# Loading v for the convolution by whole rows of all 64 images

### Which function is being tuned?

```python
# x: (64, 14, 14, 512), normalized; Wu, Wv: (512, 1024); Wo: (1024, 512)
u = silu(x @ Wu + bu)
v = silu(x @ Wv + bv)                       # (64, 14, 14, 1024)
a = rel_mlp(positions)                      # (27, 27, 1024), scaled by 0.999 ** distance
y[b, i, j, c] = sum over k, l of v[b, k, l, c] * a[i - k, j - l, c]
x = x + (u * y @ Wo + bo)
t = tokens(x)
x = t + haar_ffn(layernorm(t))              # four fc products and a gelu
```

### What does the change do?

The loads of v for all groups but the first are cut another way. Before, one load took one of the 14 rows of positions for about a third of the images (22, 21 or 21), and a sixth of the buffer was 7 such loads. After, one load takes one row for all 64 images, and the six slots of a group carry 3, 2, 2, 3, 2 and 2 loads. The first group, which is loaded while v is still being made, keeps its cut. GpSimd clears vB in two halves instead of six pieces, and the first load waits for the clearing of its half. The counts that TensorE waits for follow.

```diff
--- before.py
+++ after.py
@@ -56,9 +56,8 @@
 AR = 4
 A_SECTIONS = 4
 VC = P
-V_PIECES = 6
+V_SLOTS = ((0, 0, 3), (0, 3, 5), (0, 5, 7), (1, 0, 3), (1, 3, 5), (1, 5, 7))
 FIRST_PIECES = (0, 20, 40, 58, IMAGES)
-MORE_PIECES = (0, 22, 43, IMAGES)
 TROWS = ROWS_HALF + SIDE
 PAD = 16
 VP = ROWS_HALF * PAD
@@ -671,6 +670,14 @@
         q.dma_start(env.v[s][p * PAD:p * PAD + SIDE, kh, b0:b1, :], src).then_inc(env.v_loaded[s], 16)
 
 
+def load_rows(q, env, j, s, kh, p0, p1):
+
+    for p in range(p0, p1):
+        row = (kh * ROWS_HALF + p) * SIDE
+        src = env.v_dram[bass.ds(2 * j + s, 1), row:row + SIDE, 0:IMAGES, :].rearrange("o q b c -> (o q) b c")
+        q.dma_start(env.v[s][p * PAD:p * PAD + SIDE, kh], src).then_inc(env.v_loaded[s], 16)
+
+
 def load_A(sp, env, n, par):
 
     rows = env.a_dram.rearrange("(n c) k f -> n (c k) f", c=CC)
@@ -706,9 +713,7 @@
     HQ = CC // 2
     BANKS = HQ // 2
     BLOCKS = A_SECTIONS
-    PIECE_LOADS = ROWS_HALF * 16
-    FIRST_LOADS = 2 * (len(FIRST_PIECES) - 1)
-    PIECES = [(kh, b0, b1) for b0, b1 in zip(MORE_PIECES[:-1], MORE_PIECES[1:]) for kh in range(2)]
+    FIRST_LOADS = 2 * ROWS_HALF * (len(FIRST_PIECES) - 1)
     with ExitStack() as ctx:
         sb = lambda n, s, t=F32: ctx.enter_context(nc.sbuf_tensor(n, s, t))
         sem = lambda n: ctx.enter_context(nc.semaphore(n))
@@ -723,8 +728,8 @@
 
         @block.gpsimd
         def _(pool):
-            for kh, b0, b1 in PIECES:
-                nc.gpsimd.memset(v1[0:VP, kh, b0:b1, :], 0.0).then_inc(v1_cleared, 1)
+            for kh in range(2):
+                nc.gpsimd.memset(v1[0:VP, kh], 0.0).then_inc(v1_cleared, 1)
 
         @block.sync
         def _(sp):
@@ -733,15 +738,15 @@
                 if not (last and s == 1 and tt >= TPV - AR):
                     sp.wait_ge(T_ready, n + 1)
                     load_A(sp, env, n + AR, tt % AR)
-                if tt < V_PIECES and not (s == 1 and last):
+                if tt < len(V_SLOTS) and not (s == 1 and last):
                     if first and s == 0:
-                        sp.wait_ge(v1_cleared, tt + 1)
+                        sp.wait_ge(v1_cleared, V_SLOTS[tt][0] + 1)
                     elif tt == 0:
                         sp.wait_ge(bank_ready, BANKS * n)
                     if s == 0:
-                        load_v(sp, env, j, 1, *PIECES[tt])
+                        load_rows(sp, env, j, 1, *V_SLOTS[tt])
                     else:
-                        load_v(sp, env, j + 1, 0, *PIECES[tt])
+                        load_rows(sp, env, j + 1, 0, *V_SLOTS[tt])
 
             for s in range(2):
                 for tt in range(TPV):
@@ -780,8 +785,8 @@
                 n = 2 * TPV * j + TPV * s + tt
                 par = tt % 2
                 if tt == 0:
-                    early = 0 if s else FIRST_LOADS - V_PIECES
-                    pe.wait_ge(v_loaded[s], PIECE_LOADS * (V_PIECES * (j + 1) + early))
+                    early = 2 * ROWS_HALF if s else FIRST_LOADS
+                    pe.wait_ge(v_loaded[s], 16 * (2 * ROWS_HALF * j + early))
                 pe.wait_ge(T_ready, n + 1)
                 for qq in range(BANKS):
                     bank = ps[par * BANKS + qq]
```

### Where does the old version spend its time?

One profiled execution on the slowest core, in us unless ns is written; L12 is line 12 of the kernel. 1 busy time (PEld: TensorE's weight loads), 2 busy tenths in 40 slices (PEclk: granted clock), 3 DMA queues, 4 the chain that ended last, 5 costly groups with the idle time before them and its releaser, 6 DMA issues.

```text
span 2901.8 us, 50397 instructions
## 1 busy us (share of the span) xinstructions
PE 2795.6 (96%) x17050; PEld 2405.1 (83%) x17050; DVE 1945.5 (67%) x3798; ACT 1001.3 (35%) x1901; POOL 346.9 (12%) x303
## 2 busy tenths in 40 slices
PE   8999999999789999799999999999999999999998
PEld 6767877877688889688888888888888888888888
DVE  4456556555578898666667667777766666667674
ACT  5223333333223333323333333333333333333333
POOL 2021001011200000011111111111111111111120
PEclk9999999999999999999999999999999999999997
DMA  3356676676799998622222332222222222222310
GB/s 137 125 169 169 173 211 165 176 205 183 168 294 322 310 329 266 226 66 74 73 72 75 92 89 76 73 72 72 86 83 77 72 72 72 72 72 79 93 47 23
DMA packets 327543, 385.21 MB, mean 133 GB/s; under 512 B 89185, under 2 KB 239457, under 8 KB 321966
## 3 DMA queue, kind: packets, MB, share of 16 engines
q1 hardware_dynamic: 202782, 274.95, 31.1%
q10 hardware_dynamic: 124656, 108.91, 14.1%
HBM read 221.20 MB, written 162.53 MB: 132 GB/s over the span
## 4 chain that ended last, share of the span: by engine, by line
PE 56%; DVE 1%; issue 1%; SPq 0%; DMA 0%; ACT 0%; POOL 0%; DVEq 0%; POOLq 0%
PE work L1032 28%; PE acc L1032 18%; PE ffn L1032 10%; SPq L952 0%; PE ffn L1057 0%; DMA x<-in_fc_wT 0%; DMA x<-w_scratch 0%; DVE zh L1269 0%; DVE u L1266 0%; ACT w_hi L1132 0%; DVE s L1215 0%; DVE zl L1271 0%; DVE xtl L1198 0%; DVE r L1244 0%; DVE w_lo L1221 0%
## 5 line engine op out<-in xcount | busy, mean ns | idle before, releaser
L1153 ACT ACTIVATE u<-work,bu 128x512 f32<-128x512 f32 (+1 forms) x200 | 136.2, 681 | 778.8 <-PE work L1032 702.9
L1301 DVE TENSOR_TENSOR hl<-hf,hh 128x256 fp32r<-128x256 f32 (+1 forms) x400 | 168.0, 420 | 326.0 <-ACT hh L1173 326.0
L688 DVE STREAM_TRANSPOSE T<-xt 128x672 f32<-128x672 f32 x448 | 344.6, 840 | 56.2 <-PE psB L794 51.9
L1032 PE MATMUL work<-xth,wu_hi 128*128 128x512 f32 (+1 forms) x800 | 316.6, 396 | 10.5 <-DVE xtl L1198 10.5
L1032 PE MATMUL acc<-wo_hi,zh 128*128 128x512 f32 x784 | 310.8, 396 | 12.8 <-DVE zl L1271 12.8
L596 PE MATMUL psVA<-wv_hi,xthA 128*128 128x512 f32 x784 | 319.4, 407 | 0.0
L1032 PE MATMUL work<-xtl,wu_hi 128*128 128x512 f32 (+1 forms) x800 | 314.0, 392 | 0.0
L1032 PE MATMUL work<-xth,wu_lo 128*128 128x512 f32 (+1 forms) x800 | 313.7, 392 | 0.0
L596 PE MATMUL psVA<-wv_lo,xthA 128*128 128x512 f32 x784 | 311.2, 397 | 0.0
L596 PE MATMUL psVA<-wv_hi,xtlA 128*128 128x512 f32 x784 | 310.9, 397 | 0.0
L1032 PE MATMUL acc<-wo_hi,zl 128*128 128x512 f32 x784 | 310.8, 396 | 0.0
(11 more groups left out here) (133 smaller groups left out, 5550.4 us busy)
## 6 DMA issues: line engine op xcount, KB each, us to landing
y_scratch<-yB ACTq DMA_DIRECT2D x128, 392.0 KB, 8.4
xA<-in_x SPq DMA_DIRECT2D x98, 256.0 KB, 3.4
xt_scratch<-xtA SPq DMA_DIRECT2D x98, 256.0 KB, 3.5
xt<-xt_scratch SPq DMA_DIRECT2D x24, 1024.0 KB, 7.6
x<-in_x SPq DMA_DIRECT2D x24, 1024.0 KB, 5.2
out<-r SPq DMA_DIRECT2D x24, 1024.0 KB, 5.2
y<-y_scratch SPq DMA_DIRECT2D x232, 98.0 KB, 2.7
xt<-rel_kernel SPq DMA_DIRECT2D x256, 74.5 KB, 7.1
```

The lines of the kernel that those rows point to most:

```text
L688: tr = nc.vector.transpose(turned[:, :, jj], windows)
L1032: mm = nc.tensor.matmul(out, a[p], b[q], start=(first and i == 0), stop=(last and i == 2))
L1153: nc.scalar.activation(u[:, m % 2, 0:n], work[m % 2][:, 0:n], ACT.Silu, bias=bu[:, m:m + 1]).then_inc(u_ready, 1)
L1301: nc.vector.tensor_tensor(hl[:, m % HR, 0:pairs], hf[:, m % 2, 0:pairs], hh[:, m % HR, 0:pairs].bitcast(F32), ALU.subtract).then_inc(hl_re ...
```

### What were the times without the change?

| what | value |
|---|---|
| time, median of 3 runs | 2921.53 us |
| the profiled execution: time, span | 2903.6 us, 2901.8 us |
| granted TensorE clock, mean of the span | 0.982 |
| convolution: first and last start of a matmul of `psB` | 783.5 us, 1176.7 us |
| convolution, 783 to 1192 us: DMA share, rate | 0.91, 292 GB/s |
| store of y (392 KB): issue to landing, median | 8.4 us |
| ScalarE's waits for these stores, 770 to 1140 us | 55.9 us in 28 waits |
| one clearing of a piece of vB by GpSimd, 6 of them | 2.35 us |
| last v load for the group that starts at 987.16 us: requests in queue | 970.32 to 974.1 us |
| loads of v, one each | 147 or 154 KB (14 partitions) |

### What did the forecast say?

The prediction took DMA to bound the convolution, with TensorE close behind. Minus 3.5 us for faster loads and up to plus 4.5 us for clearing v1 gave plus 1 us: 2923 us, no change, range 2896 to 2955 us.

### What happened to the run time?

New time over old: 1.0551, so slower.

The kernel takes 3084.19 us after the change (median of 4 runs, 3058.07 to 3088.82) against 2919.49 us before (4 runs): a ratio of 1.0551, 95% interval 1.0517 to 1.0585. It is 5.5% slower. The profiled execution took 3083.25 us with a span of 3081.5 us, 179.7 us more than the span before.

A forecast was written before the change was run, and what follows sets the result against it.

The forecast's parts named there:

- DMA sets the pace and TensorE is close behind: Convolution: DMA engines 0.95 to 0.96 busy set the time, TensorE nearly as busy; at best 34 us can be won.
- I estimate 1% more rate: Loads of v in the convolution: longer packets save 0.5 us in each of seven reloads, minus 3.5 us.
- the sum: Convolution: minus 3.5 us from faster loads and up to plus 4.5 us from clearing v1, given as plus 1 us.
- SyncE's issuing is not what is late: Loads of v: fewer issues (42 to 14 per buffer) win nothing, as v is queued some 13 us before it lands.
- The clearing of v1: First clearing of the second v buffer: its first load may start 4.7 us later, up to plus 4.5 us.
- The strongest way to slower: Convolution: 32 KB packets delay y's stores, 5 us in each of seven buffers, 2957 us; slower by over 0.5%: chance 0.30.
- The way to faster: Convolution: v overtakes y, whose buffers have slack; most of 34 us goes, 2895 us; faster by over 0.5%: chance 0.23.

### Why was the prediction wrong?

The main cause of the measured 5.5%: the loads of v became slow where they enter SBUF. Each load writes with 14 engines to 14 neighbouring partitions, a band, and while all 14 wrote to one band it took some 101 to 119 GB/s in all. By the times of the packets, short ones that go through seven bands in turn let the engines drift onto different bands, and whole rows of 32 KB, two or three to a slot, keep them together. One packet then ran at 10.6 GB/s instead of 24 (3.09 us for 32 KB against 0.44 us for 10.5 KB), and the DMA engines, nearly as busy as before (0.94 and 0.96 of the time), moved 208 instead of 314 GB/s. Writing the very same 32 KB packets to partitions 8 apart brought the kernel from 3083 to 2950 us, and with 12 or more v packets under way a packet took 2.19 us so and 3.64 us side by side.

- **"DMA sets the pace and TensorE is close behind" held.** It was also the reason why the error was so costly: in a stage with DMA engines 0.96 busy there is little idle time to take up what packets lose.
- **"I estimate 1% more rate", because packets grow from 11 to 32 KB, is the step that failed.** It took the sign from the packets' size and the size from nothing. Measured was a third less rate (208 instead of 314 GB/s), and the v packets of one engine took 300 us instead of 166; where the sum had plus 1 us, the kernel took 165 us more. The forecast never asked which partitions a load writes to and how many engines meet there. The trace of the kernel before had a sign of it in its packets: those of 11,264 B took 0.70 us at the median and 1.32 us at the start of a burst, those of 10,752 B only 0.44 us.
- **"SyncE's issuing is not what is late" held**: with a third of the issues SyncE waited 357.8 us for VectorE's table in the changed kernel. That issuing can become the limit was seen only when partitions 8 apart doubled the price of an issue and took the kernel before to 2978 us.
- **The clearing of v1 (the second v buffer, vB in the trace), put at up to 4.5 us, had about the right size for the wait**: SyncE waited 5.2 us for it. In the time it can't be told apart, since the first group took 84.7 us instead of 56.7, with slow packets throughout.
- **The strongest way to slower (slower had 0.30 in all), that long packets hold up the stores of y, had the chain right and its size wrong.** Its 2957 us already lay just outside the stated range of 2896 to 2955. Lateness did move from v to y: TensorE's waits for v at the turns between buffers fell from 20.0 to 6.4 us, and ScalarE's for y's stores rose from 55.9 to 372.4 us. But it was sized with packets of 1.7 us at the old rate, 5 us for each of seven reloads. Measured was 3.09 us a packet and 174.3/7 = 25 us for each, 60 of the 174 us being TensorE's matmuls at a lower granted clock (0.85 instead of 0.96).
- **The way to faster, v overtaking y, came true in its first half only.** v was in time at most turns, three times with no gap at all; with a third less rate it was worth nothing.

How much of the loss is band and how much packet length is parted only in steps, each of one run, and the steps do not simply add up (placing the long packets 8 partitions apart gave 134 us by itself): with the order of bands kept, cutting the packets in three gave 77 us; taking the two or three rows of a slot in turn gave 56 us more; the last 35 us to the kernel before lie in seven rows in turn against two or three, uneven slots (3, 2, 2 rows) and the later clearing, and were not parted. That placement is what makes packets slow in a crowd is shown with both lengths: with 12 or more v packets under way 3.64 us against 2.19 for 32 KB, and 0.88 against 0.60 for 11 KB. That the engines' drift is what the short packets bring is not shown: it is read from the packets' times and fits all four kernels with neighbouring partitions, but the records do not name the engine of a packet.

### What carries over to other kernels?

Before making a load's packets longer, look at where its packets land: here a load whose engines all wrote to 14 neighbouring partitions had a low ceiling of its own, 101 to 119 GB/s, and loads for other partitions beside it, or partitions further apart, got past it. A DMA share near 1 says that the engines are occupied, not that bytes move; compare GB/s and the time of a packet with its size. When one class of transfers slows down, the wait shows up at another (here y's stores and PSUM's copies), so the engine named in the wait list need not be the place to mend.

### What did the runs show of the hardware?

- 14 packets that write side by side to 14 partitions at once: 119 GB/s together with 11 KB packets, 101 GB/s with 32 KB, which is 8.5 and 7.2 GB/s for one engine, against 24 GB/s for the median packet of 10,752 B in the kernel before. The Trainium skill ("SBUF — State Buffer", "Door 1: The DMA port swizzle") has about 27 GB/s as the bound of one port, and 104 GB/s measured for 16 partitions of four ports. The 101 GB/s agree with it; the 119 GB/s, with the engines not quite in step, lie above.
- The same packets with 12 or more v packets under way, 14 neighbouring partitions against 14 partitions 8 apart: 3.64 against 2.19 us for 32 KB, 0.88 against 0.60 us for 11 KB; with 3 to 6 under way the short ones took 0.43 and 0.45 us.
- The order of equal loads matters: with 42 loads of 11 KB a group the kernel took 3006 us with the pieces of a row in succession and 2950 us with rows in turn, one run each.
- A load with 14 partitions 8 apart cost SyncE 0.78 us to issue, one with 14 neighbouring partitions 0.33 to 0.38 us.
